# Shared-key attention: values of four key tiles in every other step, first passes between the scores, a ring of eight, GpSimd sums of four tiles

### What does this kernel compute?

```python
nx = _rmsnorm(X, g1)
Q = (nx @ Wq.T).reshape(B, S, H, dk).transpose(0, 2, 1, 3)   # B=2, S=2048, H=4, dk=32
Kc = nx @ Wkc.T
Vc = nx @ Wvc.T
scores = jnp.einsum('bhsd,btd->bhst', Q, Kc) * scale
attn = jax.nn.softmax(scores, axis=-1)
out = jnp.einsum('bhst,btd->bhsd', attn, Vc)
```

### What was edited?

Values are multiplied in steps 2, 4 and 6 of a unit, four key tiles each time, and the last four in `close`. The ring that holds the exponentiated tiles grows from six to eight. GpSimd adds tiles in fours (three adds each, the second and third in place on the running total), three such groups and one pair per unit: ten additions, for four groups of sums on TensorE. Outside steps 0 and 5 the first half of a step's first passes goes between the two scores. The negated maxima move from their own tile to eight columns of the bank `misc`.

```diff
--- before.py
+++ after.py
@@ -753,11 +753,14 @@
 NE = 8
 UNITS = 2 * BB
 P1 = 2 * BPT * NCH
-RING = 6
+RING = 8
+VALUES_AT = 2
 UQ = 256
 UT = UQ // P
 SUMS = 3
-PAIR_SUMS = KT // 2 - 1
+QUADS_OF_TILES = 3
+ADDS = 3 * QUADS_OF_TILES + 1
+SUMS_PER_UNIT = QUADS_OF_TILES + 1
 GRP = 4
 
 
@@ -776,7 +779,6 @@
         pt = m.sb("pt", [P, RING, HB, UQ])
         psum = m.sb("psum", [P, SUMS, HB, UQ])
         mxp = m.sb("mxp", [P, HB * UT, NCH])
-        negm = m.sb("negm", [P, HB, UT])
         mt = m.sb("mt", [P, UT, HB * DK])
         ots = m.sb("ots", [P, 2, UQ])
         rd = m.sb("rd", [P, UT, HB])
@@ -784,6 +786,7 @@
         stb = m.ps("stb", 4)
         pvb = m.ps("pvb")
         misc = m.ps("misc")
+        negm = misc[:, BLK - HB * UT:BLK].rearrange("p (h t) -> p h t", t=UT)
 
         r_done = m.sem("r_done")
         normed = m.sem("normed")
@@ -832,7 +835,7 @@
 
         def sums_with(T):
 
-            return T // KT * PAIR_SUMS + min(T % KT // 2 + 1, PAIR_SUMS)
+            return T // KT * ADDS + min(3 * (T % KT // 4) + max(T % 4, 1), ADDS)
 
         def block_of(U):
             return U % UNITS
@@ -919,10 +922,10 @@
 
                 def top(V):
                     dve.wait_ge(p1_max, V * P1 + P1)
-                    nc.vector.tensor_reduce(negm[:, :, :].rearrange("p h t -> p (h t)"), mxp[:, :, :], AXX, ALU.max,
+                    nc.vector.tensor_reduce(misc[:, BLK - HB * UT:BLK], mxp[:, :, :], AXX, ALU.max,
                                             negate=True).then_inc(m_neg, 1)
                     dve.wait_ge(m_neg, V + 1)
-                    nt = negm[:, :, :].rearrange("p h t -> p t h")
+                    nt = negm.rearrange("p h t -> p t h")
                     hi, lo = mt[:, :, 0:HB * DK:DK], mt[:, :, 1:HB * DK:DK]
                     nc.vector.tensor_copy(hi.bitcast(F32R), nt).then_inc(m_split, 1)
                     dve.wait_ge(m_split, V * 2 + 1)
@@ -1084,13 +1087,20 @@
 
                 for U in range(BATCH * UNITS):
                     between(U)
-                    for k in range(PAIR_SUMS):
-                        T, n = U * KT + 2 * k, U * PAIR_SUMS + k
+                    for j in range(SUMS_PER_UNIT):
+                        T, n = U * KT + 4 * j, U * SUMS_PER_UNIT + j
+                        total = psum[:, n % SUMS, :, :]
                         pool.wait_ge(exp_done, T + 2)
                         if n >= SUMS:
                             pool.wait_ge(den_mm, n - SUMS + 1)
-                        nc.gpsimd.tensor_tensor(psum[:, n % SUMS, :, :], pt[:, T % RING, :, :], pt[:, (T + 1) % RING, :, :],
+                        nc.gpsimd.tensor_tensor(total, pt[:, T % RING, :, :], pt[:, (T + 1) % RING, :, :],
                                                 ALU.add).then_inc(summed, 1)
+                        if j < QUADS_OF_TILES:
+                            for i in (2, 3):
+                                pool.wait_ge(exp_done, T + i + 1)
+                                pool.wait_ge(summed, U * ADDS + 3 * j + i - 1)
+                                nc.gpsimd.tensor_tensor(total, total, pt[:, (T + i) % RING, :, :],
+                                                        ALU.add).then_inc(summed, 1)
 
             @block.tensor
             def _(pe):
@@ -1185,9 +1195,9 @@
                                                 start=(i == 0), stop=(i == KT - 1), skip_group_check=True)
                     last.then_inc(pv_mm, 1)
 
-                def sums(U, k):
-                    n = U * PAIR_SUMS + k
-                    pe.wait_ge(summed, n + 1)
+                def sums(U, j):
+                    n = U * SUMS_PER_UNIT + j
+                    pe.wait_ge(summed, U * ADDS + min(3 * j + 3, ADDS))
                     for h in range(HB):
                         last = nc.tensor.matmul(pvb[h * DK:(h + 1) * DK, UQ:2 * UQ], ones[:, :], psum[:, n % SUMS, h, :],
                                                 start=False, stop=False, skip_group_check=True)
@@ -1202,9 +1212,10 @@
                     last.then_inc(den_last, 1)
 
                 def close(U):
-                    values(U, KT - 2)
-                    values(U, KT - 1)
-                    sums(U, PAIR_SUMS - 1)
+                    for i in range(KT - 2 * VALUES_AT, KT):
+                        values(U, i)
+                    for j in range(SUMS_PER_UNIT - 2, SUMS_PER_UNIT):
+                        sums(U, j)
                     last_sums(U)
 
                 def post(U):
@@ -1237,19 +1248,22 @@
                             if gi == 0 and u > 0:
                                 close(U - 1)
                             scores(U, 2 * gi)
+                            if gi not in (0, TURN):
+                                passes(gi, 0)
                             scores(U, 2 * gi + 1)
                             if gi == TURN and u + 2 < UNITS:
                                 project(U + 2)
                             if gi == TURN and u + 1 < UNITS:
                                 max_rows(U + 1)
-                            passes(gi, 0)
+                            if gi in (0, TURN):
+                                passes(gi, 0)
                             if gi == 0 and u > 0:
                                 post(U - 1)
-                            if gi > 0:
-                                values(U, 2 * gi - 2)
-                                values(U, 2 * gi - 1)
-                            if gi > 1:
-                                sums(U, gi - 2)
+                            if gi > 0 and gi % VALUES_AT == 0:
+                                for i in range(2 * (gi - VALUES_AT), 2 * gi):
+                                    values(U, i)
+                                if gi >= 4:
+                                    sums(U, gi // 2 - 2)
                             passes(gi, 1)
                     close(U)
                     post(U)
```

### What did one profiled run look like?

How to read it: one execution, slowest core, us unless ns; L and a number is a source line. 1 busy time by engine, 2 the same in 40 slices (tenths; PEclk the granted TensorE clock), 3 DMA queues, 4 the chain that set the end, 5 groups by cost and what they waited for, 6 DMA issues and landing times. The chain is left out here.

```text
span 2132.1 us, 37484 instructions
## 1 busy us (share of the span) xinstructions
PE 1776.5 (83%) x13932; PEld 1337.1 (63%) x13932; DVE 1470.4 (69%) x3418; ACT 973.6 (46%) x2147; POOL 921.5 (43%) x637
## 2 busy tenths in 40 slices
PE   3799999997599999899997699757997799556993
PEld 2677777776356665456655576536885677444883
DVE  5678887776678873777875688787787768352234
ACT  2465565555136556255554354423342443123664
POOL 3556655564135656055553266640002200436454
PEclk9999999999589999599998799978999899777997
DMA  4211221111100000000000133278000000023763
GB/s 164 75 74 67 81 80 64 73 68 38 42 1 2 1 1 1 0 2 1 1 1 1 59 97 100 65 193 186 1 1 0 1 1 5 32 91 109 209 221 119
DMA packets 78469, 124.11 MB, mean 58 GB/s; under 512 B 11824, under 2 KB 43440, under 8 KB 77776
## 3 DMA queue, kind: packets, MB, share of 16 engines
q1 hardware_dynamic: 73744, 112.31, 17.3%
q0 software_dynamic: 4544, 9.41, 1.3%
HBM read 59.19 MB, written 28.94 MB: 41 GB/s over the span
## 5 line engine op out<-in xcount | busy, mean ns | idle before, releaser
L1092 POOL TENSOR_TENSOR mb_psum<-mb_pt 128x1024 f32<-128x1024 f32 x112 | 267.0, 2387 | 294.7 <-ACT mb_pt L1052 293.6
L1052 ACT ACTIVATE mb_pt<-mb_stb 128x1024 f32<-128x1024 f32 x256 | 249.2, 1021 | 145.5 <-PE mb_stb L1173 144.3
L917 DVE TENSOR_REDUCE mb_mxp<-mb_p1b 128x1 f32<-128x512 f32 x352 | 231.3, 684 | 52.9 <-PE mb_p1b L1157 49.1
L351 DVE TENSOR_TENSOR ma_tr<-ma_pbank,ma_cs 128x512 f32<-128x512 f32 x256 | 161.5, 683 | 64.0 <-PE ma_pbank L66 53.6
L2469 PE MATMUL mc_pv<-mc_pt,mc_v 128*128 128x256 f32 x544 | 151.0, 404 | 42.0 <-DVE mc_pt L2272 42.0
L1157 PE MATMUL mb_p1b<-mb_ks,mb_qs 96*128 96x512 f32 x352 | 153.5, 481 | 6.2 <-DVE mb_qs L910 3.0
L2272 DVE COPY mc_pt<-mc_tb 128x512 f32<-128x512 f32 (+1 forms) x144 | 94.1, 659 | 88.4 <-PE mc_tb L2454 63.6
L441 POOL TENSOR_TENSOR ma_qt<-ma_tr,ma_swp 128x512 f32<-128x512 f32 x64 | 82.4, 1290 | 161.2 <-DMA ma_swp<-ma_tr 160.9
L1173 PE MATMUL mb_stb<-mb_qs,mb_ks 98*128 98x512 f32 x512 | 144.8, 404 | 0.8 <-ACT mb_pt L1052 0.8
L490 ACT ACTIVATE ma_e<-ma_sbank,ma_mx 128x80 f32<-128x80 f32 x512 | 119.2, 367 | 51.0 <-DVE ma_mx L358 51.0
L1184 PE MATMUL mb_pvb<-mb_pt,mb_v 128*32 128x256 f32 x2048 | 137.8, 387 | 0.0
(11 more groups left out here) (404 smaller groups left out, 4736.9 us busy)
## 6 DMA issues: line engine op xcount, KB each, us to landing
ma_swp<-ma_tr SPq DMA_DIRECT2D x256, 128.0 KB, 2.0
md_wslot<-d_weights SPq DMA_DIRECT2D x39, 516.0 KB
d_xs<-mw_blank SPq DMA_DIRECT2D x1, 16899.0 KB, 76.6
mb_gb<-b_gates SPq DMA_DIRECT2D x64, 256.0 KB, 3.3
md_xs<-d_xs SPq DMA_DIRECT2D x39, 131.0 KB
md_work<-d_ret SPq DMA_DIRECT2D x8, 512.0 KB, 6.7
mg_X<-x SPq DMA_DIRECT2D x4, 512.0 KB, 11.4
ma_cs<-cs SPq DMA_DIRECT2D x1, 2048.0 KB, 9.8
```

Of the source, the lines that this page charges most:

```text
L351: nc.vector.tensor_tensor(tr[:, G % TRS, part, :, :], pbank[:, i % 2, :].rearrange("p (c t) -> p c t", c=2), cs[:, b // 2, part, None, :]. ...
L917: nc.vector.tensor_reduce(mxp[:, r // NCH, r % NCH:r % NCH + 1], pass_bank(r), AXX, ALU.max).then_inc(p1_max, 1)
L1052: nc.scalar.activation(pt[:, T % RING, :, :].rearrange("p (b h) q -> p b (h q)", b=2), stb[:, 2 * (i % 2):2 * (i % 2) + 2, :], ACT.Exp, sc ...
L1092: nc.gpsimd.tensor_tensor(psum[:, n % SUMS, :, :], pt[:, T % RING, :, :], pt[:, (T + 1) % RING, :, :], ALU.add).then_inc(summed, 1)
```

### What were the times without the change?

| what | us |
|---|---|
| median of three runs | 2135.59 |
| profiled execution, its own time | 2133.88 |
| its span | 2132.1 |
| TensorE (PE) busy in the span | 1776.5 |
| VectorE (DVE) busy | 1470.4 |
| ScalarE (ACT) busy | 973.6 |
| GpSimd (POOL) busy | 921.5 |
| first and last start of the second-pass scores L1173 | 598.5 and 1135.0 |
| first start of the evacuation that ends a unit, L1035 | 638.7 |
| the same, seventh unit | 823.72 |
| the same, eighth unit, the last of batch 0 | 845.68 |

### What was predicted before the run?

The prediction took TensorE to set the pace: 2135.6 us, less 26 on twelve blocks and 2 on first blocks, plus 10 lost in last blocks, gave 2117.6. It said 2116 us, range 2096 to 2131.

### Did it help?

Run time went up by 2.2%.

The changed kernel takes 2178.7 us (median of eight runs, 2172.12 to 2184.24) against 2131.3 us before (eight runs, 2126.73 to 2135.93): a ratio of 1.022, 95% interval 1.0201 to 1.0239. The forecast was 2116 us.

The account below looks back on a forecast made before the run.

Parts of the forecast that it names:

- TensorE sets the pace, 30.8 us per unit: In ordinary query blocks: TensorE is busy 31.67 of 32 us at full clock, and each block takes 30.8 us.
- Four visits fewer save 2.7 us, three groups of sums 1.0 us, 3.7 us in all: TensorE, per block: four visits to the values instead of eight and three fewer groups of sums save at most 3.7 us.
- VectorE takes 1.5 us of it back per unit: VectorE's maxima run short while TensorE stays away about 2.8 us; of 3.7 us saved per block, 2.2 us remain.
- 26 us gained on twelve blocks: Blocks with first passes: the remaining 2.2 us per block give 26 us over twelve blocks.
- Five us lost per last unit: Last block of each batch: GpSimd's ten additions delay the closing sums, about 5 us lost per batch, 10 in all.
- The first blocks gain 2 us: The two first blocks of the batches: 2 us gained.
- The way to the other side, 2144 us: GpSimd's chain delays ordinary blocks, VectorE idles in heavy steps: 26 us vanish, 10 us loss stays, 2144 us; slower 0.07.

### Why was the prediction wrong?

The forecast was 2116 us (range 2096 to 2131), 20 us faster than the 2135.6 us then known; the changed kernel took 2178.7 us against 2131.3 (ratio 1.022, 1.0201 to 1.0239).

**Main cause.** In a unit with first passes, VectorE's 32 maxima of 0.68 us and its other work take about 25 of the 31.4 us. The change gathers TensorE's other work (values of four tiles, sums) into four long visits, stretches between full-width matmuls, where there were eight, and puts half of a step's first passes between its two scores (dealing), away from the visit. During a visit no first pass comes; VectorE has 0.84 us in hand, then idles 1.6 to 2.0 us, and between the visits TensorE waits for VectorE bank by bank. Ordinary units (the second to the sixth of each batch) took 33.5 us (35.1 in four of ten) instead of 31.4: 27.0 us of the 44 by which the spans differ. What shows it: with the maxima cut to half their columns in both kernels, the ordinary unit fell from 34.1 us on the mean to 29.7 with the change and only from 31.4 to 30.35 without it, and the change became a gain of 0.65 us per unit. With the grouping of the values alone (beside the ring of eight and the new place of the negated maxima) the unit took 34.1 us and the kernel 1.0224 times the time of before. Dealing is a cost of its own: with the scores of a step together again the unit took 32.8 us, and with dealing kept but values in every step 32.5 us.

**Second cause.** GpSimd's ten additions of 2.38 us hold the last unit of each batch, which has no first passes: 28.7 and 30.1 us against 21.9 to 22.0, 14.9 us in all. In the one that ends at 865.60 they run back to back from 839.54 to 863.98. Its first addition and its end in the changed kernel (timeline; TensorE's sums wait for GpSimd twice):

```profile
839.54 2.38 POOL L1096 TENSOR_TENSOR mb_psum<-mb_pt 128x1024 f32<-128x1024 f32 x1 [2.77 <-ACT mb_pt L1055]
...
858.07 1.02 PEld L1194 LDWEIGHTS mb_pvb<-mb_pt,mb_v 128*32 128x32 f32 x24 [0.36 <-issue]
...
861.63 2.35 POOL L1096 TENSOR_TENSOR mb_psum<-mb_pt 128x1024 f32<-128x1024 f32 x1
861.73 0.16 PEld L1202 LDWEIGHTS mb_pvb<-mb_psum,mb_ones 128*32 128x32 f32 x8 [1.87 <-POOL mb_psum L1102]
...
864.03 0.16 PEld L1202 LDWEIGHTS mb_pvb<-mb_psum,mb_ones 128*32 128x32 f32 x8 [2.15 <-POOL mb_psum L1096]
```

With the seven pair sums put back these units took 24.95 us, 3.8 and 5.1 us less: 8.9 of the 14.9 us belong to the additions in fours. The other 6.0 us stay with the grouping: with it alone these units took 24.95 us as well. In both kernels GpSimd waited twice for 0.8 us in the last unit of batch 0 until TensorE had freed a buffer of the sums; the rest was not traced.

Step by step:

- *TensorE sets the pace, 30.8 us per unit.* Right for the kernel before, though the 30.8 us average five ordinary units of 31.4 us with the seventh of 27.95: halving the maxima bought it only 1.05 us.
- *Four visits fewer save 2.7 us, three groups of sums 1.0 us, 3.7 us in all.* The sum was too much: the visits were overrated and the sums underrated. The price of a change into the 32-column products and back was taken as 0.68 us, of which 0.41 us is the gap behind a visit. From the first load of a visit to the next other load it is 1.43 us for 24 matmuls before (712.61 to 714.04 in the trace) and 2.30 us for 40 after (720.55 to 722.85): 0.87 / 16 = 0.054 us per matmul. So the 24 matmuls of three groups of sums are 1.30 us of work, and only about 0.13 us of the 1.43 is a fixed price; the 0.41 us was mostly matmuls still streaming. These 0.13 us leave out the way into the visit, but the kernels with half maxima bear a small price out: the change gained 0.65 us per unit there while the wait for the split queries grew by 1.0 us, so about 1.7 us were saved (an estimate), of which 1.3 are the sums and 0.4 the four visits. The Trainium skill, "TensorEngine Tiling (Array Packing)", section Key Properties, says that changing the tiling mode drains TensorE; this trace fits that, with a gap of 0.41 us between the last narrow load and the next wide one behind a visit of 1.43 us and one of 2.30 us alike. A drain of work that must be done anyway isn't saved by changing less often.
- *VectorE takes 1.5 us of it back per unit.* The mechanism was named and its size was the failed step. The sum allowed VectorE a full stock of three banks, 2.05 us, against 2.8 us of absence, so 0.8 us idle per visit; it had 0.84 us in hand and idled 1.57 and 2.01 us. What VectorE's pace costs shows in the halved maxima: they gave the changed kernel 4.4 us per unit (0.65 of it the clock, which no longer fell) and the kernel before 1.05 us, so the change made VectorE dearer by about 3.3 us and not by 1.5. In this kernel the stock was not full when a visit began, as the passes before it had themselves waited for banks to come free, and dealing puts two more score matmuls between the last pass and the visit: with the scores of a step together again each idle was 0.33 to 0.47 us shorter and the kernel took 2165.06 us.
- *26 us gained on twelve blocks.* Ten ordinary ones lost 27.0 us, the two seventh ones 2.1 us.
- *The wait for the split queries was overlooked.* Values stood in step 5 beside the projection and covered VectorE's and ScalarE's work on it; without them TensorE waits for the low part of the queries of the unit after next for 1.43 us instead of 0.41, and with values in every step again for 0.67 us.
- *TensorE's clock was overlooked.* In four of ten ordinary units it fell to half for about 3.4 us and the unit took 1.6 us longer, 6.4 us of the 27.0.
- *Five us lost per last unit.* Right in kind; 6.8 and 8.1 us in the trace. The forecast's own two times for the closing sums, 851.3 and 845.3, are 6.0 us apart, and the last unit took 21.96 us before, not 22.1. In the changed kernel the additions took 24.4 us from the first start to the last end, against 23.9 in the forecast.
- *The first blocks gain 2 us.* Wrong: from its first second-pass score to its evacuation the first unit of batch 0 took 41.3 us instead of 40.2, that of batch 1 40.0 us (914.56 to 954.53) instead of 37.6 (894.76 to 932.38).
- *The way to the other side, 2144 us.* It named both causes but let the 26 us only vanish. They turned into a loss of 29.1 us, ten ordinary units and the two seventh ones together.

### What carries over to other kernels?

Two engines that feed each other through three small buffers lost here when the work of one was gathered: before grouping one engine's other work, compare the length of the new gap with the stock that the trace shows the other engine really has at that point, not with what the buffers could hold. A gap between two kinds of matmul is a saving only as far as it stays when the stretch before it gets longer or shorter; compare two lengths and take the difference. And when additions move to an idle engine, look at the stretch where nothing else is going on, since there its chain can be the whole time, as the ten additions nearly were in the last unit (24.4 of 28.7 us).

### What did the runs show of the hardware?

**The clock falls in a kernel that looks busy.** One of the four ordinary units of the changed kernel in which it happens, in stretches of 2 us:

```profile
690.00:692.00 2.00, 1.51 (x13) 1.27 (x11) 0.92 (x4) 1.28 (x4) 1.86 (x2) 1.00 0.01 4
692.00:694.00 2.00, 1.30 (x5) 0.86 (x5) 1.91 (x4) 1.66 (x4) 1.86 (x2) 1.00 0.02 4
694.00:696.00 2.00, 1.92 (x12) 0.74 (x15) 2.00 (x4) 1.32 (x2) 1.47 (x1) 0.71 0.00 0
696.00:698.00 2.00, 2.00 (x24) 0.91 (x20) 0.06 (x1) 0.65 (x1) 1.27 (x1) 0.50 0.00 0
698.00:700.00 2.00, 2.00 (x24) 1.18 (x17) 0.34 (x1) 0.00 (x0) 1.09 (x1) 0.94 0.00 0
```

TensorE was busy 1.51 and 1.30 of 2 us around the wait for the split queries; then the granted clock goes to 0.50, the lower of its levels, 1.2 GHz. The values of the visit (695.52 to about 698.2) fall in it, and four loads of them start every 0.43 us instead of every 0.21: the unit takes 35.10 us instead of 33.45. The Trainium skill, "TensorE: Matmul & The Clock Gate", section What's actually happening, describes a clock granted by recent activity, with the states 1.2 and 2.4 GHz. The rows fit that: 1.00 and 0.50, with 0.71 and 0.94 in the two stretches in which it changes. With the scores of a step together, and with the grouping alone, the same wait of 1.42 to 1.43 us was there and the clock never fell in an ordinary unit. So the wait alone isn't enough. It fell in ordinary units of the changed kernel and of the one with pair sums put back, which both group and deal; in the changed kernel with half maxima it did not. Why was not settled.

**Column groups stream together.** A 128 x 32 matmul of 256 float32 columns is shown with 0.38 us (median), yet in a long row over the four column groups each one adds 0.054 us. The lengths of single matmuls in such a row don't give their price; the distance between loads at either end of the row does.
